# An adaLN transformer block on eight cores: VectorE divides row blocks 2 and 3 of every head's exponentials, GpSimd blocks 0 and 1 alone

## The chip, the cores and the metric

The kernel runs on the 8 cores of one Trainium2 chip, one batch element on each, with no exchange between them. The metric is the device time of the slowest core in microseconds, as the median of several runs. In a core, TensorE (PE) multiplies, VectorE (DVE), ScalarE (ACT) and GpSimd (POOL) do elementwise work, and SyncE (SP) issues the DMAs. Each engine runs its own program in order, and waits on semaphores for the others.

## The reference

Input x is (8, 512, 512); each core has S = 512 rows of F = 512 features, with 8 heads of 64.

```python
h = _layernorm(x) * (1 + ca) + sa
x = x + ga * attn(h)          # ga, gb: modulation rows, kept away from zero
h = _layernorm(x) * (1 + cb) + sb
x = x + gb * ffn(h)           # silu(gate) * up, int weights with scales

# attn: q, k, v = h @ W + b, in 8 heads
scores = einsum('bdsh,bdth->bdst', q, k) / SCALE
weights = softmax(scores, axis=-1)
feats = einsum('bdst,bdth->bdsh', weights, v)
return feats @ Wo + bo
```

The change touches the last step of the softmax alone: the division of each row's exponentials by their sum.

## The kernel before, in words

All matrix products are in single precision, made of a rounded high part and a low remainder: two or three passes on TensorE for each product. A large tile is 128 partitions by 512 float32.

The attention loop has one turn for each head h = 0 to 7. A head has four row blocks (st = 0 to 3) of 128 rows, and each block takes this path:

- TensorE writes the scores of the block to a PSUM bank (lines 562, 563); VectorE takes the row maxima of two banks at a time (`row_maxima`, line 1282); ScalarE writes the exponentials to `pr[:, h % 2, st, :]` with their row sums (`exps`, line 969); VectorE inverts two sums at a time (`row_recips`, line 1287, semaphore `rinv_done`).
- The exponentials are multiplied by the inverted sums in place. For head 0 VectorE does this (`divide_first`, line 1342). For heads 1 to 6 GpSimd does it for all four blocks (`divide`, line 1631, a tensor_tensor with the inverted sum broadcast, semaphore `p_done`). For head 7 GpSimd does blocks 0 and 1, and VectorE blocks 2 and 3 (`divide_rest`, line 1349, a tensor_scalar with the sum as its scalar, semaphore `p_rest_done`).
- TensorE transposes the divided tile in four steps j = 0 to 3 (`turn`, line 578) to one of two PSUM banks. Step (h, 0) waits for all divisions of head h. Every step waits for the low part of the step two before it (`pt_lo_done`, line 570), since it reuses that bank. ScalarE copies the high part (`weights_hi`, line 975), VectorE makes the low one (`weights_lo`, line 1291), and TensorE multiplies both with the values (`pv`, lines 587, 588). ScalarE and VectorE put the halves of the result together (`lower_half`, `join_halves`), ScalarE and GpSimd split it (`result_hi`, `result_lo`).

The work is staggered: turn h transposes head h, divides head h + 1 and takes the maxima and scores of head h + 2. VectorE's order in turn h is written out by hand:

```python
row_recips(h + 1, 0); weights_lo(h, 0); weights_lo(h, 1)
join_halves(h - 1); row_recips(h + 1, 2)
# h == 6 alone: divide_rest(7)
row_maxima(h + 2, 0); weights_lo(h, 2); weights_lo(h, 3)
row_maxima(h + 2, 2); proj_lo / first_diagonal / split_lo, where due
```

What is due at the end of a turn is `first_diagonal` in turn 0 (four tensor_scalar of 128x128, line 1361, for which TensorE's `gate_rows`, line 542, waits in turn 1, along with `proj_lo`), `proj_lo` in turns 0 to 2 (line 1271), and `split_lo(3, 0)` in turn 3 (line 1257, `Wo_lo`).

GpSimd's order in turn h is the divisions of head h + 1, and then other work: in turn 0 `mod_added(SB)` (line 1643 of 128x1024, then line 1645, which waits for it); in turn 1 `mod_added(GB)`, a product for `bo_bc` (line 1713) and `scale_wo(0)` (line 1651, two of 128x512); in turn 2 `result_lo(0)` and `bias_x(0)`; in turn 3 `scale_wo(1)`; in turn 4 `result_lo(1)`; in turn 5 `bias_x(1)` (line 1657) and `zero_point(0)` (line 1682). ScalarE's part of `mod_added(SB)` (line 997) stands in its program before the exponentials of head 1, that of `mod_added(GB)` in turn 0.

After the loop come the output projection, the second normalisation, and a feed-forward part in which TensorE is the busiest engine (lines 860, 881, 887).

Of the kernel before, what the change touches and what calls it, by code (L numbers as in the profile page):

```python
# [27 lines left out]
H, D = 8, 64  # L28
HID = 1408
KT = F // P  # L30
ST = S // P
# [86 lines left out]
def turn_pos(h, j):  # L118

    return ST * h + j  # L120


def adaln_block(nc, x, cols, b_v, b_o, wmod, w_q, w_k, w_v, w_o, w_ffn, out):
    with ExitStack() as ctx:
# [23 lines left out]
        def sem(name):  # L148
            return ctx.enter_context(nc.semaphore(name))
# [171 lines left out]
        rinv_done = sem("rinv_done")  # L321
        p_first_done = sem("p_first_done")
        p_done = sem("p_done")
        p_rest_done = sem("p_rest_done")
# [188 lines left out]
        def _(pe):  # L513
# [52 lines left out]
            def turn(h, j):  # L566
                n = turn_pos(h, j)
                if n >= 2:

                    pe.wait_ge(pt_lo_done, n - 1)  # L570
                if j == 0 and h == 0:
                    pe.wait_ge(p_first_done, ST)
                elif j == 0:
                    pe.wait_ge(p_done, ST * (h - 1) + (ST if h < H - 1 else ST // 2))
                if j == 0 and h == H - 1:
                    pe.wait_ge(p_rest_done, ST // 2)
                for st in range(ST):
                    mm = pe.transpose(TB[n % 2][:, st * P:(st + 1) * P],  # L578
                                      pr[:, h % 2, st, j * P:(j + 1) * P], ident[:, :])
                mm.then_inc(ring_ready, 1)  # L580
# [589 lines left out]
        def _(dve):  # L1170
# [76 lines left out]
            def split_lo(w, i):  # L1247
                if w == 0 and i == 1:
                    dve.wait_ge(wq_hi_last, 2)
                else:  # L1250
                    dve.wait_ge(w_hi_done[w], i + 1)
                if w == 3 and i == 0:

                    dve.wait_ge(mod_prod[SB], 1)
                ks = slice(i * KT // 2, (i + 1) * KT // 2)
                flat = "p k n -> p (k n)"
                dve.scalar_tensor_tensor(W_lo[w][:, ks, :].rearrange(flat), w_st[w][:, ks, :].rearrange(flat),
                                         QSCALE if w == 0 else 1.0,
                                         W_hi[w][:, ks, :].bitcast(F32).rearrange(flat),
                                         ALU.mult, ALU.subtract).then_inc(w_lo_done[w], 1)  # L1260
# [19 lines left out]
            def row_maxima(h, st):  # L1280
                dve.wait_ge(s_ready, ST * h + st + 2)
                dve.tensor_reduce(negmax[:, h % 2, st:st + 2], psum[:, st:st + 2, :], AXX, ALU.max, negate=True)\  # L1282
                    .then_inc(max_done, 1)

            def row_recips(h, st):
                dve.wait_ge(exp_done, ST * h + st + 2)
                dve.reciprocal(rinv[:, h % 2, st:st + 2], ssum[:, h % 2, st:st + 2]).then_inc(rinv_done, 1)  # L1287

            def weights_lo(h, j):
                dve.wait_ge(pt_hi_done, turn_pos(h, j) + 1)  # L1290
                dve.tensor_tensor(pt_lo[:, j, :], TB[turn_pos(h, j) % 2], pt_hi[:, j, :].bitcast(F32),  # L1291
                                  ALU.subtract).then_inc(pt_lo_done, 1)

            def join_halves(h):

                dve.wait_ge(c_done, h + 1)
                rows = slice(D * (h % 2), D * (h % 2) + D)
                if h >= 4 and h % 2 == 0:

                    dve.wait_ge(a_done, h // 2 - 1)  # L1300
                dve.scalar_tensor_tensor(a32[rows, h // 2 % 2, :], pv_bank(h)[0:D, :], bv_h[:, h:h + 1], c32[:, :],
                                         ALU.add, ALU.add).then_inc(joined, 1)
# [20 lines left out]
            def first_gate():  # L1323

                dve.wait_ge(gate_step, 1)
                dve.tensor_scalar(gate_sign[:, 0, :], modc[:, GA, :], 0.0, 2.0, ALU.is_ge, ALU.mult)\
                    .then_inc(gate_step, 1)
                dve.tensor_scalar(gate_abs[:, 0, :], modc[:, GA, :], -1.0, 0.25, ALU.mult, ALU.max)\
                    .then_inc(gate_step, 1)
                dve.wait_ge(gate_step, 3)  # L1330
                dve.tensor_tensor(gate_abs[:, 0, :], modc[:, GA, :], gate_abs[:, 0, :], ALU.max)\
                    .then_inc(gate_step, 1)
                dve.wait_ge(gate_step, 4)
                dve.scalar_tensor_tensor(gate_col[:, 0, :], gate_sign[:, 0, :], -1.0, gate_abs[:, 0, :],
                                         ALU.add, ALU.mult).then_inc(gate_step, 1)
# [8 lines left out]
            def divide_rest(h):  # L1344

                dve.wait_ge(rinv_done, 2 * h + 2)
                for st in range(ST // 2, ST):
                    row_ = pr[:, h % 2, st, :]
                    dve.tensor_scalar(row_, row_, rinv[:, h % 2, st:st + 1], None, ALU.mult).then_inc(p_rest_done, 1)

            def late_mods():

                dve.wait_ge(mod_mm, 4)
                for n, kind in enumerate(MODS_LATE):
                    dve.tensor_scalar(modc[:, kind, :], PJ[:, n * KT:(n + 1) * KT], float(kind == CB), None, ALU.add)\
                        .then_inc(gate_step if kind == GB else mod_col, 1)

            def first_diagonal():
                dve.wait_ge(gate_step, 5)
                for f in range(KT):  # L1360
                    d = dve.tensor_scalar(gate_diag[:, f * P:(f + 1) * P], ident[:, :],
                                          gate_col[:, 0, f:f + 1], None, ALU.mult)
                d.then_inc(diag_done, 1)
# [45 lines left out]
            for h in range(H):  # L1409
                if h < H - 1:  # L1410
                    row_recips(h + 1, 0)
                if h == 5:
                    split_lo(3, 1)
                if h == 0:
                    dve.wait_ge(mod_mm, 3)
                    dve.tensor_scalar(modc[:, GA, :], PVB[:, 0:KT], 0.0, None, ALU.add).then_inc(gate_step, 1)
                weights_lo(h, 0)
                if h == 0:
                    first_gate()
                weights_lo(h, 1)  # L1420
                if 0 < h < H - 1:
                    join_halves(h - 1)
                if h < H - 1:
                    row_recips(h + 1, 2)
                if h == H - 2:
                    divide_rest(H - 1)
                if h + 2 < H:
                    row_maxima(h + 2, 0)
                weights_lo(h, 2)
                weights_lo(h, 3)  # L1430
                if h == H - 1:
                    join_halves(h - 1)
                if h + 2 < H:
                    row_maxima(h + 2, 2)
                if h == 0:
                    first_diagonal()
                if h in FILL:
                    proj_lo(*FILL[h])
                if h == 3:
                    split_lo(3, 0)  # L1440
                if h == H - 2:
                    late_mods()
# [167 lines left out]
        def _(pool):  # L1610
# [14 lines left out]
                pool.tensor_tensor(rstd[:, ts], veps[:, ts], neg_half[:, ts], ALU.pow).then_inc(pow_done, 1)  # L1625

            def divide(h, st):
                if st % 2 == 0:
                    pool.wait_ge(rinv_done, 2 * h + st // 2 + 1)
                row_ = pr[:, h % 2, st, :]  # L1630
                pool.tensor_tensor(row_, row_, rinv[:, h % 2, st:st + 1].to_broadcast([P, S]), ALU.mult)\  # L1631
                    .then_inc(p_done, 1)
# [66 lines left out]
            mod_added(GA)  # L1699
            for h in range(H):  # L1700
                if h < H - 1:
                    for st in range(ST if h + 1 < H - 1 else ST // 2):
                        divide(h + 1, st)
                if h and h % 2 == 0:
                    result_lo(h // 2 - 1)
                if h == 0:
                    mod_added(SB)
                if h == 1:
                    mod_added(GB)
                if h == 1:  # L1710
                    pool.wait_ge(gate_done, 1)
                    pool.wait_ge(bo_loaded, 16)
                    pool.tensor_tensor(bo_bc[:, :], bo_bc[:, :], gate_a[:, :], ALU.mult).then_inc(bo_scaled, 1)
                if h in (1, 3):
                    scale_wo(h // 2)
                if h in (2, 5):
                    bias_x(h // 4)
                if h == H - 1:
                    second_gate()
                if h >= 5:  # L1720
                    zero_point(h - 5)
# [52 lines left out]
```

## Time and profile before

| | |
|---|---|
| Time, median of 3 runs | 200.7 us (200.22 to 209.46) |
| Time of the profiled execution | 200.96 us |
| Its span on the slowest core (core 0) | 199.2 us |
| Spans of all cores | 194.6 to 199.2 us |
| Busy: PE, DVE, ACT, POOL | 92%, 68%, 63%, 37% |
| POOL's divisions (line 1631) | 26, in all 27.4 us |
| VectorE's divisions of head 7 (line 1349) | 2, 486 ns each |

The span runs from the first to the last instruction of core 0; the time has 1.8 us more around it. POOL works mostly in the attention loop, from about 54 to 119 us, and there all four engines are busy most of the time, so that the totals over the span say little on which of them the loop waits for. In a row of the timeline, the first number is the start, the second the time from the start of the first to the end of the last of a group; the brackets give idle time before it and what ended it. An instruction's duration includes time in which it was started and could not yet proceed.

### The profile page before, as it was taken

Reading aid. Unit: us, or ns where it says so; the run is one execution under the profiler, and the core shown is the slowest. Engines: PE = TensorE matmul, PEld = TensorE weight load, DVE = VectorE, ACT = ScalarE, POOL = GpSimd, SP = SyncE. Lnnn points to the kernel's source line nnn. Section 1 sums busy time; section 2 is a strip of 40 time slices with the busy share of each in tenths; the row PEclk is TensorE's granted clock in tenths of the full one; section 3 lists DMA queues with packets and bytes.
Section 4 is the critical chain, followed back from the end, with each engine's and each line's share of the span. In section 5 each row is a group of like instructions: output and inputs, shape, how many; then the busy total and the mean of one; then the engine's idle time right before and its main releaser. Section 6 shows DMA issues by size and latency. Waiting matters only on the chain.

```text
span 199.2 us, 2754 instructions; the slowest of 8 cores (194.6 to 199.2 us)
## 1 busy us (share of the span) xinstructions
PE 182.5 (92%) x978; PEld 150.6 (76%) x978; DVE 136.2 (68%) x248; ACT 126.2 (63%) x234; POOL 73.6 (37%) x76
## 2 busy tenths in 40 slices
PE   6998899999997998898899989899999999999950
PEld 6977688888875786786586766699997788889930
DVE  2684895779999958599798757969534554345560
ACT  3041927938998398998998795856477565414210
POOL 5100100060087999997697981312000000000160
PEclk9995599999999999999999999999999999999997
DMA  4999990499571759869995000000000000000023
GB/s 90 279 332 316 333 319 23 106 243 309 124 237 41 160 158 285 239 175 294 307 337 212 0 2 0 5 0 0 3 0 2 0 3 0 0 0 0 3 109 112
DMA packets 10914, 25.68 MB, mean 129 GB/s; under 512 B 1296, under 2 KB 1296, under 8 KB 10896
## 3 DMA queue, kind: packets, MB, share of 16 engines
q1 hardware_dynamic: 10896, 25.45, 42.4%
q8 instruction: 10, 0.16, 0.3%
q14 instruction: 8, 0.07, 0.1%
HBM read 20.47 MB, written 1.05 MB: 108 GB/s over the span
## 4 chain that ended last, share of the span: by engine, by line
PE 58%; DVE 15%; ACT 11%; DMA 5%; issue 4%; SPq 2%; POOL 2%; POOLq 1%; ACTq 0%; DVEq 0%
PE banks L860 20%; PE banks L604 5%; DMA wmod_stage<-wmod 5%; PE banks L525 5%; PE banks L881 4%; PE banks L887 4%; PE banks L578 4%; DVE negmax L1282 3%; PE banks L657 3%; ACT pr L969 2%; DVE pt_lo L1291 2%; ACT square_out L1008 2%; ACT pt_hi L975 2%; PE banks L587 2%; PE banks L588 1%
## 5 line engine op out<-in xcount | busy, mean ns | idle before, releaser
L1631 POOL TENSOR_TENSOR pr<-pr,rinv 128x512 f32<-128x512 f32 x26 | 27.4, 1076 | 15.1 <-DVE rinv L1287 14.8
L860 PE MATMUL banks<-h_lo,w_ff 128*128 128x256 f32 (+1 forms) x136 | 26.2, 315 | 0.4 <-DVE h_lo L1505 0.4
L860 PE MATMUL banks<-h_hi,w_ff 128*128 128x256 f32 (+1 forms) x136 | 26.2, 315 | 0.1
L969 ACT ACTIVATE pr<-banks,negmax 128x512 f32<-128x512 f32 x32 | 22.1, 699 | 2.1 <-DVE negmax L1282 1.9
L1291 DVE TENSOR_TENSOR pt_lo<-banks,pt_hi 128x512 fp32r<-128x512 f32 x32 | 20.9, 683 | 3.7 <-ACT pt_hi L975 3.7
L860 PEld LDWEIGHTS banks<-h_hi,w_ff 128*128 128x128 f32 x136 | 21.1, 190 | 2.9 <-issue 0.5
L1732 POOL TENSOR_TENSOR xr<-xr,t 128x512 f32<-128x512 f32 x3 | 3.8, 1286 | 51.6 <-DVE t L1542 51.6
L860 PEld LDWEIGHTS banks<-h_lo,w_ff 128*128 128x128 f32 x136 | 20.7, 190 | 2.2 <-DVE h_lo L1505 0.6
L578 PEld LDWEIGHTS banks<-ident,pr 128*128 128x128 f32 x128 | 14.1, 140 | 9.3 <-DVE pt_lo L1291 6.0
L975 ACT ACTIVATE pt_hi<-banks 128x512 fp32r<-128x512 f32 x32 | 18.9, 611 | 3.1 <-PE banks L578 3.1
L1552 DVE SCALAR_TENSOR_TENSOR a_sb<-tanh_sb,banks 128x256 f32<-128x256 f32 (+1 forms) x17 | 8.5, 499 | 18.0 <-ACT tanh_sb L1147 17.6
L578 PE MATMUL banks<-ident,pr 128*128 128x128 f32 x128 | 18.1, 278 | 2.8 <-POOL pr L1631 2.0
L1163 ACT ACTIVATE g_hi<-g 128x256 fp32r<-128x256 f32 (+1 forms) x17 | 8.2, 482 | 19.1 <-DVE g L1555 19.1
L1282 DVE TENSOR_REDUCE negmax<-banks 128x2 f32<-128x1024 f32 x16 | 19.2, 1210 | 0.0
L1008 ACT ACTIVATE square_out<-w_raw 128x1536 bf16<-128x1536 int32 x11 | 16.3, 1480 | 0.2
L1643 POOL TENSOR_TENSOR wmod_stage<-wmod_stage 128x1024 f32<-128x1024 f32 x3 | 7.2, 2395 | 20.4 <-ACT wmod_stage L997 20.4
L1147 ACT ACTIVATE tanh_sb<-banks,sg_half 128x256 f32<-128x256 f32 (+1 forms) x17 | 9.0, 530 | 8.8 <-PE banks L860 8.8
L1563 DVE TENSOR_TENSOR g_lo<-g,g_hi 128x256 fp32r<-128x256 f32 (+1 forms) x17 | 8.6, 503 | 8.4 <-ACT g_hi L1163 8.4
L562 PE MATMUL banks<-kt,qt 128*128 128x512 f32 x32 | 13.3, 416 | 0.5 <-ACT pr L969 0.4
L881 PE MATMUL banks<-w_ff,g_hi 128*128 128x512 f32 x44 | 13.4, 401 | 0.2 <-ACT g_hi L1163 0.2
L587 PE MATMUL banks<-pt_hi,v_sb 128*128 128x512 f32 x32 | 13.5, 423 | 0.0
L887 PE MATMUL banks<-w_ff,g_lo 128*128 128x512 f32 x44 | 13.0, 391 | 0.0
(166 smaller groups left out, 403.9 us busy)
## 6 DMA issues: line engine op xcount, KB each, us to landing
w_raw<-w_ffn SPq DMA_DIRECT2D x11, 768.0 KB, 10.5
wmod_stage<-wmod SPq DMA_DIRECT2D x4, 1024.0 KB, 14.2
wmod_stage<-wmod SPq DMA_DIRECT2D x3, 512.0 KB, 8.4
kt<-k_hi SPq DMA_DIRECT2D x12, 128.0 KB, 2.6
xr<-x SPq DMA_DIRECT2D x4, 256.0 KB, 4.5
wq_stage<-w_q SPq DMA_DIRECT2D x2, 512.0 KB, 12.2
wk_stage<-w_k SPq DMA_DIRECT2D x2, 512.0 KB, 14.0
wv_stage<-w_v SPq DMA_DIRECT2D x2, 512.0 KB, 13.7
```

The costliest lines, as they stand in the source:

```text
L562: pe.matmul(SC[st], qt[:, pb, w, rows], kt[:, pb, w, :], start=True, stop=False)
L578: mm = pe.transpose(TB[n % 2][:, st * P:(st + 1) * P], pr[:, h % 2, st, j * P:(j + 1) * P], ident[:, :])
L587: pe.matmul(pv_bank(h), lhs, pt_hi[:, j, :], start=(j == 0), stop=False)
L860: mm = pe.matmul(bank, lhs, (h2_lo if part == 1 else h2_hi)[:, k, t0:t1], start=(n == 0), stop=(n == KT * parts - 1))
L881: pe.matmul(Y[s], ring(g_hi, i)[:, cols_], w_ff[m][:, 2, :], start=(m == 0), stop=False)
L887: mm = pe.matmul(Y[s], ring(g_lo, i)[:, cols_], w_ff[m][:, 2, :], start=False, stop=last)
L969: act.activation(pr[:, h % 2, st, :], SC[st], ACT.Exp, bias=negmax[:, h % 2, st:st + 1], scale=1.0, accum_out=ssum[:, h % 2, st:st + 1]).t ...
L975: act.activation(pt_hi[:, j, :], TB[n % 2], ACT.Copy).then_inc(pt_hi_done, 1)
L1008: act.activation(square_out[:, :, :], w_raw[m][:, :, :], ACT.Square, accum_out=squares[:, m:m + 1])\
L1282: dve.tensor_reduce(negmax[:, h % 2, st:st + 2], psum[:, st:st + 2, :], AXX, ALU.max, negate=True)\
L1291: dve.tensor_tensor(pt_lo[:, j, :], TB[turn_pos(h, j) % 2], pt_hi[:, j, :].bitcast(F32), ALU.subtract).then_inc(pt_lo_done, 1)
L1631: pool.tensor_tensor(row_, row_, rinv[:, h % 2, st:st + 1].to_broadcast([P, S]), ALU.mult)\
```

## The change

`divide_rest(h + 1)` now stands in every turn h < 7 of VectorE's program, right behind `row_recips(h + 1, 2)`, and GpSimd divides blocks 0 and 1 alone of every head from 1 on. The first transpose of a head waits for two counts: two divisions of each engine for every head so far.

```diff
                 elif j == 0:
-                    pe.wait_ge(p_done, ST * (h - 1) + (ST if h < H - 1 else ST // 2))
-                if j == 0 and h == H - 1:
-                    pe.wait_ge(p_rest_done, ST // 2)
+                    pe.wait_ge(p_done, ST // 2 * h)
+                    pe.wait_ge(p_rest_done, ST // 2 * h)
@@ VectorE, turn h
-                if h == H - 2:
-                    divide_rest(H - 1)
+                if h < H - 1:
+                    divide_rest(h + 1)
@@ GpSimd
             def divide(h, st):
-                if st % 2 == 0:
-                    pool.wait_ge(rinv_done, 2 * h + st // 2 + 1)
+                if st == 0:
+                    pool.wait_ge(rinv_done, 2 * h + 1)
@@
                 if h < H - 1:
-                    for st in range(ST if h + 1 < H - 1 else ST // 2):
+                    for st in range(ST // 2):
                         divide(h + 1, st)
```

## Rows read from the trace of the kernel before

**Rows 1.** The page: busy time of each engine, and the chain's shares

```profile
PE 182.5 (92%) x978; PEld 150.6 (76%) x978; DVE 136.2 (68%) x248; ACT 126.2 (63%) x234; POOL 73.6 (37%) x76
...
PE 58%; DVE 15%; ACT 11%; DMA 5%; issue 4%; SPq 2%; POOL 2%; POOLq 1%; ACTq 0%; DVEq 0%
```

**Rows 2.** Waits, 52 to 116 us: who waited for whom, total, times, longest

```profile
PE banks L578 <- POOL pr L1631: 2.0, 3, 1.5
```

**Rows 3.** The chain that ended last, in time: start, us, what

```profile
61.20 2.65 DVE gate_diag L1361 x4
...
80.27 1.16 ACT pr L969 x3
...
88.33 2.25 DVE Wo_lo L1257
```

**Rows 4.** Cost of a division: groups by shape (POOL), timeline (DVE, head 7)

```profile
L1631 POOL TENSOR_TENSOR pr<-pr,rinv 128x512 f32<-128x512 f32 x26 | 27.4, 1076 | 15.1 <-DVE rinv L1287 14.8
...
107.67 0.88 DVE L1349 TENSOR_SCALAR pr<-pr,rinv 128x512 f32<-128x512 f32 x2
```

**Rows 5.** Timeline, DVE: instructions that met one of POOL, and one that did not

```profile
55.24 0.57 DVE L1326 TENSOR_SCALAR gate_sign<-modc 128x4 f32<-128x4 f32 x1
...
61.11 1.11 DVE L1361 TENSOR_SCALAR gate_diag<-ident,gate_col 128x128 f32<-128x128 f32 x1
...
62.34 1.31 DVE L1361 TENSOR_SCALAR gate_diag<-ident,gate_col 128x128 f32<-128x128 f32 x1
...
88.24 2.34 DVE L1257 SCALAR_TENSOR_TENSOR Wo_lo<-wo_stage,Wo_hi 128x1024 fp32r<-128x1024 f32 x1
...
97.56 1.21 DVE L1257 SCALAR_TENSOR_TENSOR Wo_lo<-wo_stage,Wo_hi 128x1024 fp32r<-128x1024 f32 x1
```

**Rows 6.** Timeline, POOL: the same stretches

```profile
54.75 2.04 POOL L1631 TENSOR_TENSOR pr<-pr,rinv 128x512 f32<-128x512 f32 x2 [9.69 <-DVE rinv L1287]
...
59.76 2.39 POOL L1643 TENSOR_TENSOR wmod_stage<-wmod_stage 128x1024 f32<-128x1024 f32 x1
62.22 1.34 POOL L1645 TENSOR_TENSOR wmod_stage<-wmod_stage 128x512 f32<-128x512 f32 x1
...
64.66 4.04 POOL L1631 TENSOR_TENSOR pr<-pr,rinv 128x512 f32<-128x512 f32 x4 [1.09 <-DVE rinv L1287]
...
86.96 2.54 POOL L1651 TENSOR_TENSOR wo_stage<-wo_stage,gate_a 128x512 f32<-128x512 f32 x2
...
97.72 1.94 POOL L1631 TENSOR_TENSOR pr<-pr,rinv 128x512 f32<-128x512 f32 x1 [1.56 <-DVE rinv L1287]
```

**Rows 7.** Timeline, DVE: around the place of the new divisions, turns 0 to 5

```profile
57.60 1.20 DVE L1282 TENSOR_REDUCE negmax<-banks 128x2 f32<-128x1024 f32 x1
...
66.42 1.20 DVE L1282 TENSOR_REDUCE negmax<-banks 128x2 f32<-128x1024 f32 x1
67.53 1.27 DVE L1291 TENSOR_TENSOR pt_lo<-banks,pt_hi 128x512 fp32r<-128x512 f32 x2
...
75.10 1.20 DVE L1282 TENSOR_REDUCE negmax<-banks 128x2 f32<-128x1024 f32 x1
...
81.64 0.17 DVE L1287 RECIPROCAL rinv<-ssum 128x2 f32<-128x2 f32 x1 [0.59 <-ACT pr L969]
...
84.79 1.20 DVE L1282 TENSOR_REDUCE negmax<-banks 128x2 f32<-128x1024 f32 x1
...
97.48 0.17 DVE L1287 RECIPROCAL rinv<-ssum 128x2 f32<-128x2 f32 x1 [1.22 <-ACT pr L969]
...
100.63 1.21 DVE L1282 TENSOR_REDUCE negmax<-banks 128x2 f32<-128x1024 f32 x1
```

**Rows 8.** Timeline, PE: first transposes of heads 2, 3 and 6

```profile
70.52 1.03 PE L578 MATMUL banks<-ident,pr 128*128 128x128 f32 x8
...
80.30 1.06 PE L578 MATMUL banks<-ident,pr 128*128 128x128 f32 x8 [1.50 <-POOL pr L1631]
...
102.98 1.06 PE L578 MATMUL banks<-ident,pr 128*128 128x128 f32 x8
```

## The prediction

> **What bounds the kernel now.** I first read the page's shares. TensorE is 92% busy and holds 58% of the chain, VectorE 15%, ScalarE 11%, GpSimd 2% [rows 1]. The reader is to see that GpSimd, which the change relieves, is hardly on that chain. The waits of the loop say the same from the other side: TensorE waits for a GpSimd division three times, 2.0 us in all [rows 2], and 1.50 of it is one wait, ahead of head 3's first transpose [rows 8]. The chain in order of time then shows who leads in the loop. In turn 0 it passes through VectorE's `gate_diag` at 61.20, for which TensorE's `gate_rows` waits; at 80.27 it is on ScalarE with head 4's exponentials; at 88.33 it is on VectorE again, with `Wo_lo` [rows 3]. So the 1.50 at 80.30 lies beside the chain: ScalarE leads there, and TensorE would only come earlier to its next wait. What GpSimd can give back directly is small; what is put into VectorE's queue at the end of turns 0 and 3 is on the chain.
>
> **Costs of one division.** On GpSimd 1,076 ns on average; on VectorE two took 0.88 us, 0.44 each, and GpSimd had nothing to do in that time [rows 4]. Twelve are moved (two for heads 1 to 6): GpSimd loses 12 x 1.04, about 12.5 us, VectorE gains 12 x 0.44 = 5.3 us, if nothing is in its way. Head 7 stays as it is. The new waits of TensorE add nothing by themselves: the divisions stand ahead of `weights_lo(h, 2)` in VectorE's order, and the first transpose of the next head waits for that anyway (line 570).
>
> **What is in the way.** Both engines touch SBUF, and the timeline shows them excluding each other. `gate_diag` of 128x128 started at 61.11 took 1.11, until 62.22; GpSimd's 128x1024 addition ran from 59.76 to 62.15. The second one fitted before 62.34. The third took 1.31, until 63.65, while GpSimd's next instruction ran from 62.22 to 63.56 [rows 5, 6]. `Wo_lo` took 1.21 alone and 2.34 when it came just as the second of two GpSimd instructions (86.96 to 89.50) had begun; and when it came first, at 97.56, the GpSimd division behind it took 1.94 in place of 1.04 [rows 5, 6]. So whoever is first holds the other for its whole instruction. Two things I take from the same rows: a VectorE instruction that waits gets in between two of GpSimd (`gate_sign`, issued at 55.24 inside the first of two divisions, ended at 55.81, at their border), and a waiting GpSimd instruction gets in between two of VectorE (between the second and third `gate_diag`).
>
> The Trainium skill, page "SBUF — State Buffer", section "Who interferes with whom", has this as an exclusive lock: a tensor_scalar in a two-port mode or a two-input operation on VectorE and a GpSimd instruction fully block each other, in the order of issue. By that rule the change would be worse than its busy time says, as by the rows. Another page speaks for the change: "GPSIMD Engine Reference", section "Engine selection", gives elementwise work to VectorE, as GpSimd is about twice as slow for two inputs; by it alone the outcome would be the first rival's below.
>
> **Turn by turn.** Here "shift" is how much later than before the work runs.
>
> Turn 0. GpSimd's first two divisions end at 54.75 + 2.04 = 56.79 [rows 6]. Two fewer follow, so the addition of 2.39 starts there (its input comes from ScalarE work that stands ahead of head 1's exponentials) and ends at 59.18. VectorE comes to its first division at 57.60, where the maxima were [rows 7], waits until 59.18, and is done at 59.62. GpSimd's next, 1.34, has arrived and runs to 60.96; VectorE's second ends at 61.4. The maxima start 3.8 later than before. But `gate_diag` then finds GpSimd idle. It took 2.65 [rows 3]; its price alone no row shows, the nearest is the second one, which fitted in 0.12 [rows 5], so between 4 x 0.12 and 4 x 0.2, about 0.7: 1.95 back. This work is on the chain, and `gate_rows` follows it. Shift: 3.8 - 1.95 = **1.85**.
>
> Turn 1. All is 1.85 later. GpSimd's two divisions begin at 64.66 + 1.85 and end at 68.55; VectorE comes at 66.42 + 1.85 = 68.27 [rows 6, 7], gets in at 68.55, is done at 68.97; the 2.4 us addition (`mod_added(GB)`) runs to 71.37, the second division ends at 71.8. The maxima (1.11) and one `pt_lo` (0.6) [rows 7] bring it to 73.5, where head 2's first transpose can start. It was at 70.52 [rows 8]: 3.0 later, so **1.15** more. Before, VectorE had 70.52 - 68.13 = 2.4 us in hand here; that cover hides the two divisions, but not this collision.
>
> Turn 2. GpSimd's backlog (`scale_wo`) makes VectorE wait again, some 0.9, with the two divisions 1.85. The maxima that then come late stood at 75.10 and were done at 76.2 [rows 7]; ScalarE, which leads here, took up head 4's exponentials at 80.27 at the latest, about 4 us on [rows 3]. Hidden: **0**.
>
> Turn 3. From `rinv` of head 4 to VectorE's new place is 84.79 - 81.64 = 3.15 us [rows 7]. GpSimd's two divisions end 2.25 behind `rinv`, the first of `scale_wo` (1.27, half of 2.54) at 3.52. VectorE waits from 3.15 to 3.52, divides until 3.95, lets the second of `scale_wo` by until 5.22, and is done at 5.65: 2.5 later. `Wo_lo` behind it then meets no GpSimd work: 2.34 - 1.21 = 1.13 back [rows 5]. This is the VectorE part of the chain: **1.4**.
>
> Turn 4. GpSimd has nothing queued behind its two divisions (`result_lo` waits for ScalarE), so the pair costs about 1.0; VectorE idled 1.22 ahead of 97.48 [rows 7]: **0**.
>
> Turn 5. GpSimd's divisions end at 97.72 + 1.94 + 1.04 = 100.70; VectorE comes at 100.63, is done at 101.1; `bias_x(1)` (128x512, as `scale_wo`, 1.27) runs to 102.4, the second division to 102.85: 2.2 later. TensorE has no idle time ahead of head 6's first transpose at 102.98, so it leads here; it came 0.64 behind the `pt_lo` that it needs (100.63 + 1.11 + 0.6 = 102.34) [rows 7, 8]: **1.6**. Turn 6 gains nothing: its divisions were moved before, and GpSimd is idle at that point.
>
> Sum: 1.85 + 1.15 + 0 + 1.4 + 0 + 1.6 = 6.0 us. The sum is made against the profiled execution: its span of 199.2 grows by it, the 1.8 around the span does not, and 200.96 becomes 207.0; from the median of 200.7, 0.26 below it, **206.7**. The feed-forward part moves as a whole.
>
> **Rivals.**
>
> *The collisions don't come.* If the divisions cost their 0.44 alone, turn 0 gives 0.88 - 1.95 = -1.1 (`gate_diag` is still freed), turn 1 nothing (2.4 in hand), turn 3 0.88 - 1.13 = -0.25, turn 5 0.88 - 0.64 = 0.24: -1.1 in all, 199.6, not slower. For it: the only row of such a division on VectorE is clean. Against it: rows 5 and 6, and that VectorE reaches its new place about 2.0 us behind `rinv` in a quick turn, where GpSimd needs 2.25 for its two. It decides in one place: whether GpSimd is in an instruction when `divide_rest` comes.
>
> *The pair of divisions stays together*, with GpSimd waiting behind both. Turn 0 then costs 59.18 + 0.88 - 57.60 = 2.46, less 1.95: 0.5; turn 1 is within its cover; turn 3 0.37 + 0.88 - 1.13 = 0.1; turn 5 0.07 + 0.88 - 0.64 = 0.3. Sum 0.9: 201.6. Against it is only the border between the second and third `gate_diag`.
>
> *GpSimd wins the borders too.* In turns 1 and 5 one more GpSimd instruction would pass ahead of the first division (1.3 each at the least, by rows 6): 6.0 + 2.6, 209.3. Against it is `gate_sign`.
>
> *GpSimd was the hidden bound.* Then all 2.0 us of waiting come back: 198.7. Against it: only 2% of the chain.
>
> **How the numbers follow.** The forecast 0.58; no collisions 0.08, a pair that stays together 0.17, GpSimd winning the borders 0.13, GpSimd as bound or any larger gain 0.04. The slack that takes up delays was read on one core, and cover of 1 us more in turn 1 or 5 would leave 204 to 205, so a part of the forecast's chance lies near the bound of 204.7 (2%, about what a measurement of this kernel can tell from no change). Range: 202.0 to 209.6, to which about 0.1 is left out at either end. Faster by over 2% 0.03, within 2% 0.25, slower by over 2% 0.72. The forecast's own range is 204.5 to 208.5.
>
> **What would show it.** In the changed kernel's timeline the twelve new divisions should have durations far above 0.48, 1.3 to 2.8 in turns 0, 1, 3 and 5; the sum of their durations should be 12 us or more in place of 6. `gate_diag` should shrink from 2.65 to under 1, `Wo_lo` at turn 3 to 1.2. TensorE's wait for GpSimd ahead of the first transposes should be gone, and a larger one for VectorE stand there, 3 us or more ahead of heads 1 and 2. It would be wrong if the divisions' mean stays near 0.5, if ScalarE turns out to lead in turns 0 and 1 and hides VectorE's delay, or if TensorE's clock falls in one of the longer holes of turn 0, which no row here prices.

## The result, and the profile after

The changed kernel takes 208.72 us (median of 4 runs, 208.17 to 221.25), the kernel before 201.16 in the same session (4 runs, 200.22 to 209.46). The ratio is 1.0391, 95% interval 1.0345 to 1.0437: slower. The profiled execution took 208.17, with a span of 206.4 on core 0; the other cores' spans are 203.0 to 205.7, where before they were 194.6 to 199.2. In some executions of every kernel several cores run at a mean granted clock of 0.82 to 0.84 and take longer (221.25 and 209.46 above), and all comparisons here are of like with like.

Line numbers of the changed kernel are one lower from line 562 on: `divide_rest` is line 1348, GpSimd's `divide` 1630, `gate_col` 1333, `gate_diag` 1360, `Wo_lo` 1256, the maxima 1281. First the page of the changed kernel: busy time, the chain's shares, and the group of GpSimd's divisions.

```profile
PE 186.9 (91%) x978; PEld 152.9 (74%) x978; DVE 146.2 (71%) x260; ACT 127.1 (62%) x234; POOL 62.0 (30%) x64
...
PE 37%; DVE 28%; ACT 16%; issue 7%; DMA 5%; SPq 2%; POOL 2%; POOLq 1%; DVEq 0%; ACTq 0%
...
L1630 POOL TENSOR_TENSOR pr<-pr,rinv 128x512 f32<-128x512 f32 x14 | 15.2, 1105 | 29.0 <-DVE rinv L1286 29.0
```

GpSimd lost its 12 divisions (27.4 to 15.2 us) and the waiting that it did instead doubled, from 14.8 to 29.0 us [rows 4]. VectorE went from 136.2 to 146.2 us busy, 10.0 more where twelve divisions of 0.44 are 5.3, and from 15% to 28% of the chain [rows 1]. The waits of the changed kernel from 50 to 125 us, where before TensorE waited 2.0 us for GpSimd [rows 2], have no such row any more. TensorE's waits for `pt_lo`, 6.0 us ahead of weight loads and 0.8 ahead of matmuls before (52 to 116 us), have become these:

```profile
PEld banks L577 <- DVE pt_lo L1290: 12.4, 18, 2.9
...
PE banks L577 <- DVE pt_lo L1290: 7.1, 5, 2.5
```

The timeline of VectorE in the changed kernel, core 0, shows where the 10 us are: the new pairs in turns 0 to 5, and what stood there before [rows 5, 7].

```profile
57.30 2.29 DVE L1333 SCALAR_TENSOR_TENSOR gate_col<-gate_sign,gate_abs 128x4 f32<-128x4 f32 x1
...
60.30 1.30 DVE L1348 TENSOR_SCALAR pr<-pr,rinv 128x512 f32<-128x512 f32 x2
61.52 1.21 DVE L1281 TENSOR_REDUCE negmax<-banks 128x2 f32<-128x1024 f32 x1
...
64.98 0.86 DVE L1360 TENSOR_SCALAR gate_diag<-ident,gate_col 128x128 f32<-128x128 f32 x4
...
68.53 3.02 DVE L1348 TENSOR_SCALAR pr<-pr,rinv 128x512 f32<-128x512 f32 x2
...
78.04 1.07 DVE L1348 TENSOR_SCALAR pr<-pr,rinv 128x512 f32<-128x512 f32 x2
...
88.48 1.95 DVE L1348 TENSOR_SCALAR pr<-pr,rinv 128x512 f32<-128x512 f32 x2
...
93.81 1.21 DVE L1256 SCALAR_TENSOR_TENSOR Wo_lo<-wo_stage,Wo_hi 128x1024 fp32r<-128x1024 f32 x1
...
97.29 0.88 DVE L1348 TENSOR_SCALAR pr<-pr,rinv 128x512 f32<-128x512 f32 x2
...
105.19 3.06 DVE L1348 TENSOR_SCALAR pr<-pr,rinv 128x512 f32<-128x512 f32 x2
```

And GpSimd in the same stretch, which tells what each of them met:

```profile
57.21 2.37 POOL L1642 TENSOR_TENSOR wmod_stage<-wmod_stage 128x1024 f32<-128x1024 f32 x1
59.65 1.27 POOL L1644 TENSOR_TENSOR wmod_stage<-wmod_stage 128x512 f32<-128x512 f32 x1
66.65 2.04 POOL L1630 TENSOR_TENSOR pr<-pr,rinv 128x512 f32<-128x512 f32 x2 [5.73 <-DVE rinv L1286]
68.66 2.61 POOL L1642 TENSOR_TENSOR wmod_stage<-wmod_stage 128x1024 f32<-128x1024 f32 x1
...
87.45 2.69 POOL L1650 TENSOR_TENSOR wo_stage<-wo_stage,gate_a 128x512 f32<-128x512 f32 x2
...
102.17 2.94 POOL L1630 TENSOR_TENSOR pr<-pr,rinv 128x512 f32<-128x512 f32 x2 [2.65 <-DVE rinv L1286]
105.07 1.27 POOL L1656 TENSOR_TENSOR xr<-xr,bo_bc 128x512 f32<-128x512 f32 x1
106.43 1.53 POOL L1681 TENSOR_SCALAR w_ff<-w_raw 128x1536 fp32r<-128x1536 int32 x1
```

Turn 1 reads plainest. The first division gets in at the border of 68.66; then the addition of 1024 columns goes ahead, until 71.27, and the second division lasts 2.62 us in place of the 0.49 of a free one by the same measure. Turn 5 is the same with two smaller GpSimd instructions: 1.44 and 1.69 us. And in turn 0 it is an instruction of 128 x 4 elements, `gate_col`, that waits 2.1 us: with two divisions fewer in its way the addition began at 57.21, just ahead of it. Before, GpSimd had its first two divisions behind it at 56.79 and stood idle for 0.96 us, waiting for the next `rinv`, and VectorE's timeline of core 0 has:

```profile
56.84 0.16 DVE L1334 SCALAR_TENSOR_TENSOR gate_col<-gate_sign,gate_abs 128x4 f32<-128x4 f32 x1
...
117.48 1.72 DVE L1447 TENSOR_TENSOR a_lo<-a,a_hi 128x512 fp32r<-128x512 f32 x1 [0.95 <-ACT a_hi L986]
```

(The second row, `a_lo` behind the loop, is needed further on.)

To say where the time goes, I compare times measured from head 1's first `row_recips`, up to which nothing is changed (this leaves out 0.46 us by which core 0 of the changed kernel got there later). The table gives how much later than before the first `row_recips` of each head starts, and then `a_lo` (line 1446), which follows the loop. Each core is compared with itself before, and the median is given; in the first six columns the 8 cores lie within 0.1 us of each other.

```
kernel, cores        head 2  head 3  head 4  head 5  head 6  head 7   a_lo
forecast (summed)     1.85    3.0     3.0     4.4     4.4     6.0
changed, 2 and 4     +1.53   +3.26   +3.10   +3.98   +3.99   +6.85   +6.6
changed, other six   +1.53   +3.24   +3.09   +3.97   +3.97   +6.83   +7.9 to 8.2
```

The last column splits in two, and the granted clock tells why. Stretches of 2 us of the changed kernel, core 0: length, then busy time and count of PE, PEld, DVE, ACT, POOL, then the clock (and DMA):

```profile
106.00:108.00 2.00, 1.55 (x9) 1.04 (x8) 2.00 (x2) 1.40 (x2) 1.88 (x2) 1.00 0.98 388
108.00:110.00 2.00, 0.00 (x0) 0.00 (x0) 2.00 (x4) 0.59 (x2) 0.00 (x0) 1.00 0.97 406
110.00:112.00 2.00, 1.98 (x12) 1.61 (x13) 2.00 (x4) 1.61 (x6) 0.15 (x1) 0.90 0.07 28
112.00:114.00 2.00, 2.00 (x4) 0.88 (x3) 1.29 (x3) 1.95 (x5) 1.90 (x2) 0.50 0.00 0
```

TensorE multiplied nothing from 108 to 110, while VectorE stood in its pair of 3.06 us; behind the hole the clock fell from 2.4 to 1.2 GHz. It did so on six of the eight cores. Cores 2 and 4 had the same hole (2.47 and 2.49 us of waiting ahead of head 6's first transpose, 2.48 on core 0) and kept the full clock, so the difference of the last column, about 1.5 us, is the price of that fall.

The last computing instruction of either kernel is an addition of GpSimd's. Core 0 before, and core 0 changed:

```profile
192.84 1.26 POOL L1732 TENSOR_TENSOR xr<-xr,t 128x512 f32<-128x512 f32 x1 [1.89 <-DVE t L1542]
```

```profile
201.84 1.26 POOL L1731 TENSOR_TENSOR xr<-xr,t 128x512 f32<-128x512 f32 x1 [1.89 <-DVE t L1541]
```

From the common origin to its end it is 139.4 to 139.6 us before on all cores, and 146.5 on cores 2 and 4 and 147.9 to 148.1 on the other six after: 6.9 to 7.0 and 8.3 to 8.6 us later. I call this the shift at the end. (From `a_lo` to there it is 0.4 us more than before; no run was made for that.) What lies around this stretch is not the same on every core: the stores behind it take 3.1 to 5.4 us before and 3.2 to 4.8 after, and the origin lies at 51.8 to 54.6 before and 51.5 to 55.0 after. So a difference of spans or of times, such as the 7.6 us of the medians above, shows the cost only to within one or two us.

### The profile page after: what moved, and what is told of

Its sections match the earlier page's. It is cut to its first block, busy times and chain, and to the rows that moved or that the text cites. A ratio compares the mean times of both kernels' runs of the same rounds, so it can differ in the third digit from the quotient of the medians.

```text
span 206.4 us, 2754 instructions; the slowest of 8 cores (203.0 to 206.4 us)
## 1 busy us (share of the span) xinstructions
PE 186.9 (91%) x978; PEld 152.9 (74%) x978; DVE 146.2 (71%) x260; ACT 127.1 (62%) x234; POOL 62.0 (30%) x64
## 4 chain that ended last, share of the span: by engine, by line
PE 37%; DVE 28%; ACT 16%; issue 7%; DMA 5%; SPq 2%; POOL 2%; POOLq 1%; DVEq 0%; ACTq 0%
PE banks L859 10%; PE banks L603 5%; DMA wmod_stage<-wmod 5%; DVE negmax L1281 5%; DVE pt_lo L1290 4%; PE banks L525 3%; ACT square_out L1007 3%; DVE pr L1348 3%; PE banks L656 3%; ACT pr L968 3%; PE banks L880 2%; PE banks L886 2%; ACT w_ff L1014 2%; ACT pt_hi L974 2%; PE banks L577 2%
## 5 line engine op out<-in xcount | busy, mean ns | idle before, releaser
L577 PEld LDWEIGHTS banks<-ident,pr 128*128 128x128 f32 x128 | 15.0, 145 | 15.2 <-DVE pt_lo L1290 12.4
L577 PE MATMUL banks<-ident,pr 128*128 128x128 f32 x128 | 19.6, 289 | 7.2 <-DVE pt_lo L1290 7.1
L1630 POOL TENSOR_TENSOR pr<-pr,rinv 128x512 f32<-128x512 f32 x14 | 15.2, 1105 | 29.0 <-DVE rinv L1286 29.0
L1731 POOL TENSOR_TENSOR xr<-xr,t 128x512 f32<-128x512 f32 x3 | 3.8, 1287 | 51.5 <-DVE t L1541 51.5
L562 PE MATMUL banks<-kt,qt 128*128 128x512 f32 x32 | 13.8, 431 | 0.9 <-ACT pr L968 0.8
L586 PE MATMUL banks<-pt_hi,v_sb 128*128 128x512 f32 x32 | 14.2, 443 | 0.0
L587 PE MATMUL banks<-pt_lo,v_sb 128*128 128x512 f32 x32 | 13.3, 414 | 0.0
```

The lines of the kernel that those rows point to most:

```text
L562: pe.matmul(SC[st], qt[:, pb, w, rows], kt[:, pb, w, :], start=True, stop=False)
L577: mm = pe.transpose(TB[n % 2][:, st * P:(st + 1) * P], pr[:, h % 2, st, j * P:(j + 1) * P], ident[:, :])
L586: pe.matmul(pv_bank(h), lhs, pt_hi[:, j, :], start=(j == 0), stop=False)
L587: mm = pe.matmul(pv_bank(h), lhs, pt_lo[:, j, :], start=False, stop=(j == ST - 1))
```

## The experiments

Unless said otherwise I give the median span of the undisturbed cores, those with a mean granted clock over 0.945, with an interval from resampling the executions; the shifts are those of the undisturbed cores of the profiled execution. On that scale the kernel before has 197.6, 197.9 and 197.6 us on the three chips of the experiments, and the changed one 204.4 in the first measurement, 6.8 over that. (The one run of it on a chip where the kernel before was timed beside it has 7.2, see below.)

**The new divisions in a form with an accumulator.**

```diff
-dve.tensor_scalar(row_, row_, rinv[...], None, ALU.mult)
+dve.tensor_scalar(row_, row_, rinv[...], None, ALU.mult, ALU.add,
+                  accum_out=row_total[:, st:st + 1])
```

> Edit: the changed kernel, but VectorE's twelve new divisions (and head 7's two) are written as a tensor_scalar that also adds up its row into an unused column. That form has one SBUF input and should run at one element per cycle: about 0.69 us like the other single-rate operations of 128x512, plus a short read of the accumulator, so 1.4 to 1.5 us for a pair in place of 0.88. Collision theory (what costs is that a two-port division and a GpSimd instruction exclude each other): this form waits for no GpSimd instruction, so each pair stays near 1.5 us although it is busier. What is left is gate_col's collision in turn 0, about 1.7 us, nothing in turn 1, 0.4 in turn 3, 0.9 in turn 5, and no hole in turn 5 long enough for TensorE's clock to fall: about 3.0 over the kernel before, 204.2 us. Rival (what costs is VectorE's busy time in a full queue): 7 us more work for VectorE than the kernel before in place of 5.3, so slower than the changed kernel, 209 us or more.

201.4 us (201.2 to 201.7): 3.8 over before, 3.0 under the changed kernel. The shift at the end is 3.2 and 3.5 us on the two undisturbed cores. VectorE, core 4, in turns 0 and 1:

```profile
56.89 2.28 DVE L1334 SCALAR_TENSOR_TENSOR gate_col<-gate_sign,gate_abs 128x4 f32<-128x4 f32 x1
59.88 0.74 DVE L1349 TENSOR_SCALAR_CACHE_REDUCE pr<-pr,rinv 128x512 f32<-128x512 f32 x1
60.55 0.08 DVE L1349 DVE_READ_ACCUMULATOR pr<-pr,rinv 128x1 f32 x1
60.55 0.74 DVE L1349 TENSOR_SCALAR_CACHE_REDUCE pr<-pr,rinv 128x512 f32<-128x512 f32 x1
...
68.89 0.74 DVE L1349 TENSOR_SCALAR_CACHE_REDUCE pr<-pr,rinv 128x512 f32<-128x512 f32 x1
```

A division now costs 0.74 us in place of 0.44, and none of the fourteen is longer than 0.75, though GpSimd's addition ran beside both of turn 1. More work on VectorE gave a faster kernel. By the Trainium skill, page "SBUF — State Buffer", section "Who interferes with whom", the form that also writes its accumulator is not among those that take the shared port; the durations agree. What this form doesn't free is `gate_col`, still 2.28 us, so turn 0 costs as much as in the changed kernel (+1.65), turn 1 only 0.1 to 0.3 in place of 1.73, turn 5 1.2 in place of 2.85.

**GpSimd waits until VectorE's pair is done.** Otherwise the changed kernel: VectorE does exactly the same.

```diff
                     for st in range(ST // 2):
                         divide(h + 1, st)
+                    pool.wait_ge(p_rest_done, ST // 2 * (h + 1))
```

> Edit: the changed kernel, and GpSimd, behind its two divisions of a head, waits until VectorE has done its two before it goes on to its other work (mod_added, scale_wo, bias_x and so on). VectorE's work is the same. Collision theory: gate_col (0.16 us) and the pairs (0.9 to 1.2 us) are free of GpSimd in turns 0, 1, 3, 4 and 5; gate_diag keeps under 1 us, Wo_lo 1.2; turn 0 gives -0.8, turn 1 nothing, turn 3 -0.2, turn 5 +0.3: about 200.5 us, the same as the kernel before or a little faster. Rival (VectorE's busy time): no change against the changed kernel, 208 to 209 us, or more, as GpSimd's other work comes later.

197.6 us (196.9 to 197.9): no difference from before, 6.8 under the changed kernel. The shift at the end is -0.15 to +0.04 us on six cores. VectorE, core 0:

```profile
55.40 0.16 DVE L1333 SCALAR_TENSOR_TENSOR gate_col<-gate_sign,gate_abs 128x4 f32<-128x4 f32 x1
56.27 0.89 DVE L1348 TENSOR_SCALAR pr<-pr,rinv 128x512 f32<-128x512 f32 x2
60.53 1.12 DVE L1360 TENSOR_SCALAR gate_diag<-ident,gate_col 128x128 f32<-128x128 f32 x4
64.34 0.89 DVE L1348 TENSOR_SCALAR pr<-pr,rinv 128x512 f32<-128x512 f32 x2
...
98.37 0.88 DVE L1348 TENSOR_SCALAR pr<-pr,rinv 128x512 f32<-128x512 f32 x2
```

and GpSimd, which now stands still ahead of the addition:

```profile
57.24 2.38 POOL L1642 TENSOR_TENSOR wmod_stage<-wmod_stage 128x1024 f32<-128x1024 f32 x1 [1.89 <-DVE pr L1348]
```

The twelve divisions themselves cost the loop next to nothing; the meetings with GpSimd, theirs and that of `gate_col`, cost the whole 6.8. One meeting is left, in turn 2, where the pair takes 2.26 us, and it is hidden. Turn 0 even gains 0.76, since a pair of 0.9 is put in and `gate_diag` loses 1.6. Only turn 5 costs something, 0.67. TensorE's clock didn't fall in the loop on any undisturbed core.

**VectorE's share for heads 3, 5 and 7 alone**, that is in turns 2, 4 and 6; GpSimd does all four blocks of the others.

```diff
-                if h < H - 1:
+                if h + 1 in REST:          # REST = (3, 5, 7)
                     divide_rest(h + 1)
...
-                    for st in range(ST // 2):
+                    for st in range(ST // 2 if h + 1 in REST else ST):
```

> Edit: VectorE divides blocks 2 and 3 of heads 3, 5 and 7 alone (turns 2, 4 and 6); GpSimd keeps all four blocks of heads 1, 2, 4 and 6 as before. Theory by turns: both pairs that are new lie beside other work (4 us and 1.2 us in hand), so the time stays within 0.3 us of the kernel before, 201.2 us. Rival (each pair costs its share wherever it is): 2 of 6 new pairs, a third of the 7.5 us, 203.7 us.

197.4 us (196.9 to 198.0), no difference; the ratio of whole executions, 0.9951 (0.9855 to 1.0047), says the same. No head is shifted by more than 0.1 us, although the pair of turn 2 met GpSimd and took 2.42 us. What the forecast called hidden is hidden.

**The same for heads 2, 6 and 7**, turns 1 and 5.

> Edit: VectorE divides blocks 2 and 3 of heads 2, 6 and 7 alone (the new ones in turns 1 and 5). By the shifts measured in the changed kernel these two turns give 1.7 and 2.8 us, and 1.5 more where TensorE's clock falls behind the hole of turn 5: 4.5 to 6.0 us over the kernel before, spans of undisturbed cores near 202 to 203.5 us. Rival (each pair costs a sixth): 2.3 us.

203.2 us (203.1 to 203.3), 5.3 over before. Turn 1 costs 1.73 here, as in the changed kernel; turn 5 then costs 2.86 (+1.54 to +4.4), and the clock fell behind it on every undisturbed core, which makes `a_lo` 5.4 to 5.8 late. The pairs of core 0:

```profile
65.77 3.03 DVE L1351 TENSOR_SCALAR pr<-pr,rinv 128x512 f32<-128x512 f32 x2
...
101.50 3.06 DVE L1351 TENSOR_SCALAR pr<-pr,rinv 128x512 f32<-128x512 f32 x2
```

**The same for heads 1, 4 and 7**, turns 0 and 3. It was run twice.

> Edit: VectorE divides blocks 2 and 3 of heads 1, 4 and 7 alone (the new ones in turns 0 and 3). By the shifts measured in the changed kernel: turn 0 1.5 us, with gate_col at 2.3 us and gate_diag under 1; turn 3 0.9; 2.4 us over the kernel before, spans of undisturbed cores near 200.0 us. Together with the runs for heads 3, 5 and 2, 6 this should add up to the whole.

> Edit: none against the run e5_147 (heads 1, 4 and 7 on VectorE), whose undisturbed cores spanned 202.3 us where 200.0 was expected, most of them with a granted clock of 0.95 to 0.96. Two accounts. The clock: behind the hole that gate_col's collision makes in turn 0, TensorE's clock falls for 3.4 us, and turn 1, in which TensorE leads once no division of VectorE's is in it, then runs longer by up to 1.7 us: the shift at head 3's reciprocals should be near 3 us on cores where the clock fell, and 1.5 on a core where it did not. The turns don't add up for another reason: the shift appears elsewhere, or with the clock at full.

202.3 us (201.4 to 202.8), ratio of whole executions 1.0163 (1.001 to 1.0316), which leaves open whether it is over 2%; in the second run 200.9 (200.9 to 201.5): 4.4 and 3.3 over before, where 2.4 was expected. The shift at the end in the second run is 3.3 us on two cores and 4.2 to 4.5 on four. My first account of the surplus, that turn 1 runs longer behind a fall of the clock in turn 0, was wrong for the most part: cores on which it fell are 0.1 to 0.3 us later than the others at heads 3 and 4. The surplus is turn 3, which costs 1.4 to 1.7 us here and 0.88 in the changed kernel. VectorE's pairs, core 2, second run:

```profile
56.70 1.30 DVE L1351 TENSOR_SCALAR pr<-pr,rinv 128x512 f32<-128x512 f32 x2
...
83.43 2.79 DVE L1351 TENSOR_SCALAR pr<-pr,rinv 128x512 f32<-128x512 f32 x2
```

and GpSimd:

```profile
83.00 2.55 POOL L1653 TENSOR_TENSOR wo_stage<-wo_stage,gate_a 128x512 f32<-128x512 f32 x2
```

On core 2 the first of the two divisions lasted 2.40 us: it stood through both instructions of `scale_wo`, which ran without a delay. On four more of the six undisturbed cores it lasted 2.15 to 2.36. In the changed kernel the same pair took 1.95 and GpSimd's two 2.69 in place of 2.54: VectorE got in between them. On core 3 of this run it got in between too, and the pair was slow all the same. VectorE, then GpSimd:

```profile
85.61 2.44 DVE L1351 TENSOR_SCALAR pr<-pr,rinv 128x512 f32<-128x512 f32 x2
```

```profile
85.05 2.72 POOL L1653 TENSOR_TENSOR wo_stage<-wo_stage,gate_a 128x512 f32<-128x512 f32 x2
```

So the border decides about 0.3 us, and the rest is how early VectorE comes: 0.4 to 0.6 us behind the start of `scale_wo` here, 1.03 in the changed kernel. GpSimd, which here still divides four blocks of head 3, starts on head 4 later, on core 2 0.84 us behind the first `row_recips` in place of 0.25. On cores 3, 4, 6 and 7 the clock fell once more, from about 90 to 93 us at the end of turn 3, and at head 6 they are another 0.9 to 1.2 us later than the other two. So the parts don't add up to the whole: a shift of under 1 us decides who meets whom.

**One instruction for both blocks.**

```diff
-                for st in range(ST // 2, ST):
-                    dve.tensor_scalar(row_, row_, rinv[...], None, ALU.mult)
+                dve.tensor_tensor(rows_, rows_, rinv[...].unsqueeze(2)
+                                  .to_broadcast([P, ST // 2, S]), ALU.mult)
```

> Edit: the changed kernel, but VectorE divides blocks 2 and 3 in one instruction, a tensor_tensor of 128x1024 with the inverted sums broadcast, about 1.2 us alone (as Wo_lo of the same size) in place of two of 0.44. It has two SBUF inputs and excludes GpSimd too, but GpSimd can't get in between any more. Theory (the alternation: a waiting GpSimd instruction goes ahead of the second division): each place meets one GpSimd instruction in place of two. Turn 0 2.0, turn 1 1.4 and hidden, turn 3 0.5, turn 5 0.7 to 1.9 by who wins the border: 3.2 to 4.4 over the kernel before, 204.4 to 205.6 us. Rival (the time is VectorE's work, or the first wait alone): as slow as the changed kernel or slower, 208.7 us or more, since the work itself grows by 0.3 us a pair.

203.1 us (201.8 to 203.3), 5.5 over before and more than expected. Its form has two inputs, and a clean one takes 1.23, but nothing can get in between. VectorE, core 1:

```profile
58.09 1.63 DVE L1347 TENSOR_TENSOR pr<-pr,rinv 128x1024 f32<-128x1024 f32 x1
...
66.71 1.23 DVE L1347 TENSOR_TENSOR pr<-pr,rinv 128x1024 f32<-128x1024 f32 x1
...
101.33 2.19 DVE L1347 TENSOR_TENSOR pr<-pr,rinv 128x1024 f32<-128x1024 f32 x1
```

In turn 1 it is GpSimd's addition that waits (3.42 us in place of 2.37), and the turn costs 0.14 in place of 1.73; turn 3 0.26 in place of 0.88. Turn 0 costs 1.93, with `gate_col` at 2.29, and turn 5 2.03 in place of 2.85. So the pair's being split is nearly the whole price of turn 1, about 0.8 us of turn 5's, and nothing of turn 0's. By head 7 the two undisturbed cores are 4.4 us late, the upper end of what was expected; the clock then fell on one of them and not on the other, and their shifts at the end are 6.1 and 4.5.

**The changed kernel again**, on another chip.

> Edit: none, the changed kernel once more, beside the kernel before and the other runs of this job. By the first measurement its undisturbed cores span 6 to 7 us more than those of the kernel before (204.4 against about 197.6), with the same collisions on each core: gate_col 2.3 us, pairs of 1.3, 3.0, 1.1, 1.95, 0.9 and 3.05 us in turns 0 to 5.

205.2 us, 7.2 over the 197.9 of the kernel before on the same chip. The shifts are those of the table, and of the four undisturbed cores the two that kept the clock behind turn 5 have `a_lo` at +6.56 and +6.63, the two on which it fell at +7.99 and +8.16.

**A version that keeps what the change gives.** VectorE takes its share except for head 6, GpSimd waits for each pair, and after the loop GpSimd's `bias_x(2)` waits until `a_lo` is done.

```diff
+# REST = (1, 2, 3, 4, 5, 7)
+                    if h + 1 in REST:
+                        pool.wait_ge(p_rest_done, ...)   # 2 for each head of REST so far
...
+            pool.wait_ge(a_last, 1)                      # ahead of bias_x(2)
```

> Edit: the version that should beat both. VectorE divides blocks 2 and 3 of heads 1 to 5 and 7, GpSimd all of head 6 (turn 5 had no room: 0.7 us there in the run in which GpSimd waits); GpSimd waits behind its own divisions for VectorE's pair, as in that run; and GpSimd waits for the last a_lo before its last two additions to xr, since a_lo took 1.72 us in the kernel before for such a collision and 1.20 or less without. Collision theory: 0.9 us less than the kernel before until turn 5, 1.0 less at a_lo, nothing back: 1.9 us faster, spans of undisturbed cores near 195.7 us. Rival (VectorE's busy time counts): 4.4 us more work on VectorE, so slower than the kernel before.

> Edit: none against the run e9_yield6_alo, timed again in more rounds for a closer ratio. On undisturbed cores it spanned 195.6 us against 197.9 of the kernel before; so a ratio near 0.990, with the same shifts of -0.75 us in turn 0, -0.95 from turn 3 on, and an a_lo of 0.7 us.

195.6 us (194.7 to 196.1) and 195.0 (194.5 to 195.8): 2.3 and 2.6 under before, or 1.2 and 1.3%. Heads 5 to 7 are about 0.95 early (0.87 to 1.00), and the shift at the end is -1.8 to -2.0 us, as expected; the rest of the difference of spans is what the spans blur.

**The kernel before with the wait ahead of `bias_x(2)` alone.**

> Edit: the kernel before, with one line more: GpSimd waits for the last a_lo before its last two additions to xr. Collision theory: a_lo, which took 1.72 us in the kernel before since a GpSimd addition was under way, takes 0.7, and as it is on the chain the kernel gains 1.0 us, all of it behind the loop. Rival (1.72 is what this a_lo costs): no change, or slower by the additions that come later.

196.1 us (195.2 to 196.3), 1.5 under before. Its ratio of whole executions, 0.9941 (0.9828 to 1.0054), can't tell it from no change; its trace can. `a_lo`, which waited its way to 1.72 us before, takes 0.69 once GpSimd's two `bias_x` instructions come behind it, and the shift at the end is -0.8 to -1.0 us on all eight cores. First VectorE, then GpSimd, core 0:

```profile
115.06 0.69 DVE L1447 TENSOR_TENSOR a_lo<-a,a_hi 128x512 fp32r<-128x512 f32 x1 [0.95 <-ACT a_hi L986]
```

```profile
115.83 2.53 POOL L1657 TENSOR_TENSOR xr<-xr,bo_bc 128x512 f32<-128x512 f32 x2 [2.11 <-DVE a_lo L1447]
```

So about 1.0 us of the best version's gain is this one collision, which has nothing to do with the divisions, and the rest is turns 0 and 3.

## Why the prediction was right, and where it was wrong

The sign, the mechanism and the wide range held: 206.7 forecast in 202.0 to 209.6, 208.7 measured. The forecast's own range, 204.5 to 208.5, did not: it was 2.0 us too little, and the turns measured 0.8 more than their terms and the clock, which had no term, about 1.5. The 209.3 of the rival in which GpSimd wins the borders lies nearer, but its reason held in one turn only. That the loss is the collisions and not the work is shown twice over, by the same work without them (197.6) and by more work outside their reach (201.4). The rival without collisions would have been right about the kernel in which GpSimd waits: the moved work by itself is about free. The Trainium skill, page "GPSIMD Engine Reference", section "Engine selection", which stood behind that rival, has VectorE as the faster engine for such work, and 0.44 against 1.1 us agrees; it did not decide the time. Step by step:

- **What GpSimd can give back is small.** Its waits of TensorE, 2.0 us, are gone, and nothing came of it. Held.
- **Turn 0, 1.85 forecast, 1.54 measured**, and close by luck. The step that `divide_rest` waits until 59.18 and the maxima start 3.8 later came out at 3.5 (57.60 to 61.52, less the 0.46), but the waiting was done by `gate_col` (2.29) and not by the first division. I had followed the addition forward to 56.79 and did not look what else of VectorE's queue lay between that and the new place; `gate_col` at 56.84 is not in the forecast. In the kernel with heads 1, 4 and 7 and in the one-instruction kernel it comes back every time, at 2.29. The 1.95 taken back from `gate_diag` was 1.9 (2.73 to 0.86).
- **Turn 1, 1.15 forecast, 1.73 measured.** The pair took 3.02 where the step has 3.5, with the very sequence that it describes. What was mis-sized is the cover: I read it off TensorE (2.4 us in hand until 70.52). Head 2's first transpose indeed came only 2.4 us late by the common origin (70.52 to 73.34, less 0.46), but VectorE's own queue led into the next turn, and head 3's `row_recips` came 3.27 late. VectorE had idled before the change only in front of `q_lo` and of these `row_recips`; afterwards it did not idle at all. Before, and changed:

```profile
70.53 0.75 DVE L1271 SCALAR_TENSOR_TENSOR q_lo<-banks,bq_scaled,q_hi 128x512 fp32r<-128x512 f32 x1 [0.59 <-ACT q_hi L951]
71.86 0.17 DVE L1287 RECIPROCAL rinv<-ssum 128x2 f32<-128x2 f32 x1 [0.58 <-ACT pr L969]
```

```profile
75.59 0.15 DVE L1286 RECIPROCAL rinv<-ssum 128x2 f32<-128x2 f32 x1
```

So the cover was 0.59 + 0.58 = 1.2 us and not 2.4, and 3.02 less 1.2 is 1.8, close to the 1.73.
- **Turns 2 and 4, nothing.** Held, measured alone.
- **Turn 3, 1.4 forecast, 0.88 measured.** Pair 1.95 in place of 2.5, `Wo_lo` 1.21 as forecast. The term is fragile rather than wrong: with turn 3's other timing it was 1.4 to 1.7.
- **Turn 5, 1.6 forecast, 2.85 measured.** The largest miss in the loop. GpSimd's divisions ended at about 105.1, VectorE came at 105.19 and met `bias_x` already begun, at 105.07; then `zero_point` (1.53) went between its two divisions. The step had VectorE first, by 0.07 us (100.63 against 100.70), because it put the pair where the maxima were, 0.08 us behind the start of `row_recips`. But `divide_rest` waits for the result of `row_recips`, and the pair starts 0.20 behind it (104.99 to 105.19): that 0.12 us is more than the margin. Of the rival in which GpSimd wins the borders this is one half, in one of its two turns; in turn 1 VectorE won, as forecast.
- **TensorE's clock, not in the sum, about 1.5 measured** on six of eight cores. The forecast named it as what would make it wrong, in turn 0. A fall did come there on three cores (0.60 and 0.55 from 60 to 64 on core 0) and cost nothing: those cores are not later than the others at head 3. The one that cost came in turn 5.
- **What the trace should show.** The durations of the twelve new divisions sum to 11.8 us, a little under the 12 named, where twelve free ones of 0.49 would have 5.9. The longest in turns 0, 1, 3 and 5 are 0.91, 2.62, 1.50 and 1.69; the first lies under the 1.3 named, as `gate_col` had done the waiting. `gate_diag` and `Wo_lo` came as stated. The holes of TensorE ahead of heads 1 and 2, 3 us or more, did not: ahead of head 2 the wait was 0.45, since delays had already spread over the other waits of the turn (2.09 us at 60.25 is the largest in turns 0 and 1).

By terms at head 7, 6.0 forecast and 6.8 measured. The clock adds 1.5 on most cores and not on all, so that the shift at the end is 8.3 to 8.6 on six and 6.9 to 7.0 on two; the whole times, which the slowest core sets, differ by 7.6. That the feed-forward part moves as a whole held to within 0.4 us.

What stays open: what decides who goes first at the border of two GpSimd instructions. VectorE got in at turns 1 and 3 of the changed kernel on every core; in turn 3 of the kernel with heads 1, 4 and 7 it did on one of six undisturbed cores and not on the others. Nor is it known why the clock fell on some cores and not on others behind the same hole. No run was made for either.

## What to carry to other kernels

Where two engines exclude each other, moving work to the faster one is not priced by its own duration but by what it stands next to; a pair of instructions can be held once each. Before such a move, lay both timelines side by side for the whole turn, and move the other engine's start too in thought: a shorter queue on GpSimd starts its next long instruction earlier, into whatever of VectorE is there, however tiny. If the move is wanted all the same, let the engine with slack wait for the critical one; here six such waits of GpSimd, 0.4 to 1.95 us each, gave back the whole 6.8 of the median span.

## What was not expected of the hardware

- A VectorE instruction of 128 x 4 elements took 2.29 us in place of 0.16 when GpSimd's 128x1024 addition had begun 0.1 us ahead of it. Size is no protection.
- The form with the accumulator (0.74 us, and 0.08 to read it) is slower alone and was never held, in the fourteen instructions of any core.
- A waiting VectorE instruction does not always get in between two of GpSimd: 2.40 us for one division that stood through both.
- A hole of TensorE of 2.5 us in turn 5 was followed by the lower clock on six cores of one execution and not on the other two, at a price of about 1.5 us. A fall in turn 0 on three cores, behind a hole of 2.09 us on core 0, cost nothing: VectorE was busy there without a gap, and led.
